# The mask of the last cross attention: 128 partitions with identity weights in place of a product of one row

**Trace summary.** One profiled execution on the slowest core, in us unless ns is written; L12 is line 12 of the kernel. 1 busy time (PEld: TensorE's weight loads), 2 busy tenths in 40 slices (PEclk: granted clock), 3 DMA queues, 4 the chain that ended last, 5 costly groups with the idle time before them and its releaser, 6 DMA issues. The chain is left out here.

```text
span 712.1 us, 12199 instructions; the slowest of 8 cores (691.4 to 712.1 us)
## 1 busy us (share of the span) xinstructions
PE 636.2 (89%) x4684; PEld 513.2 (72%) x4684; DVE 458.2 (64%) x893; ACT 334.8 (47%) x647; POOL 265.7 (37%) x227
## 2 busy tenths in 40 slices
PE   6958869996899999989877999996998999989995
PEld 4646659983465555549666999995788999985783
DVE  3476576768698888811556666768658677762347
ACT  4325443344535666565246456642266666531251
POOL 3460050027242233000533579856106889600011
PEclk9859989998899999999979789999799899996598
DMA  8950000000363000000943456572301856300000
GB/s 228 254 166 19 2 0 2 2 1 0 117 218 119 30 31 2 1 1 7 288 74 119 131 167 199 160 226 83 119 2 44 253 164 193 119 0 1 1 1 15
DMA packets 43745, 63.35 MB, mean 89 GB/s; under 512 B 7621, under 2 KB 36136, under 8 KB 43368
## 3 DMA queue, kind: packets, MB, share of 16 engines
q1 hardware_dynamic: 43688, 62.58, 29.5%
HBM read 58.84 MB, written 5.05 MB: 90 GB/s over the span
## 5 line engine op out<-in xcount | busy, mean ns | idle before, releaser
L865 POOL TENSOR_TENSOR f_w1l<-raw,f_w1h 128x512 fp32r<-128x512 f32 x56 | 70.7, 1295 | 75.9 <-ACT f_w1h L837 75.9
L1568 DVE TENSOR_REDUCE self_mp<-ps 128x1 f32<-128x512 f32 x128 | 82.0, 685 | 14.3 <-PE ps L1369 12.7
L909 DVE CAST f_hh<-ps 128x256 fp32r<-128x256 f32 x128 | 53.9, 421 | 51.6 <-ACT ps L853 51.0
L1506 ACT ACTIVATE self_pr<-ps 128x1024 f32<-128x1024 f32 x64 | 65.5, 1024 | 40.9 <-PE ps L1454 40.9
L771 PE MATMUL ps<-f_hh,f_w2h 128*128 128x256 f32 x256 | 75.3, 294 | 8.1 <-DVE f_hl L911 8.1
L871 POOL TENSOR_TENSOR f_w2l<-raw,f_w2h 128x512 fp32r<-128x512 f32 x56 | 71.0, 1296 | 9.8 <-ACT f_w2h L841 9.7
L853 ACT ACTIVATE ps<-ps,vec_sb 128x256 f32<-128x256 f32 x96 | 43.0, 448 | 67.4 <-PE ps L773 67.3
L771 PE MATMUL ps<-f_xh,f_w1h 128*128 128x256 f32 x256 | 74.4, 291 | 0.1
L773 PE MATMUL ps<-f_hh,f_w2l 128*128 128x256 f32 x256 | 74.2, 290 | 0.0
L772 PE MATMUL ps<-f_hl,f_w2h 128*128 128x256 f32 x256 | 74.2, 290 | 0.0
L772 PE MATMUL ps<-f_xl,f_w1h 128*128 128x256 f32 x256 | 74.1, 289 | 0.0
(11 more groups left out here) (343 smaller groups left out, 1466.6 us busy)
## 6 DMA issues: line engine op xcount, KB each, us to landing
raw<-in_f_w SPq DMA_DIRECT2D x38, 1024.0 KB, 8.7
raw<-in_fa_w SPq DMA_DIRECT2D x2, 1024.0 KB, 9.0
self_kh<-self_keys SPq DMA_DIRECT2D x4, 512.0 KB, 4.0
f_gate<-gates SPq DMA_DIRECT2D x2, 1024.0 KB, 6.4
self_kk<-self_keys SPq DMA_DIRECT2D x3, 512.0 KB, 7.2
bias_table<-bias_by_offset SPq DMA_DIRECT2D x2, 616.0 KB, 10.7
x_all<-in_xT SPq DMA_DIRECT2D x2, 512.0 KB, 5.7
square_a_sb<-in_square_a SPq DMA_DIRECT2D x1, 1024.0 KB, 11.5
```

Source lines behind the costliest of these rows:

```text
L865: pool.tensor_tensor(piece1(w1l[:, e % slots], q), piece1(raw1(e), q), piece1(w1h[:, e % slots], q).bitcast(F32), ALU.subtract).then_inc(w ...
L909: dve.tensor_copy(hh[:, f % RING, :], hidden).then_inc(h_high, 1)
L1506: act.activation(pr[:, step % 2, :, :].rearrange("p (a h) q -> p a h q", a=2), m.ps[:, 2 * (step % 2):2 * (step % 2) + 2, :].rearrange("p ...
L1568: dve.tensor_reduce(mp[:, g % 2, i, j, half:half + 1], source, AX, ALU.max).then_inc(misc_free, 1)
```

**Starting point.**

| | before |
|---|---|
| time, median of 3 runs | 711.9 us (708.85 to 714.84) |
| profiled execution, its own time | 713.85 us |
| its span, slowest core (core 2) | 712.1 us |
| spans of cores 0, 1, 3 | 699.2, 699.5, 698.9 us |
| spans of cores 4, 6 | 708.8, 708.5 us |
| spans of cores 5, 7 | 691.4, 692.7 us |
| mean granted TensorE clock, cores 0 to 7 | 0.938, 0.938, 0.912, 0.936, 0.923, 0.949, 0.926, 0.952 |
| busy PE / DVE / ACT / POOL, core 2 | 636.2 / 458.2 / 334.8 / 265.7 us |

**Computes.**

```python
def _L3_xattn_ref(x, context, context_mask, Wq, bq, Wk, bk, Wv, bv, Wp, bp):
    ...
    q = (jnp.einsum('btc,oc->bto', x, Wq) + bq).reshape(B, T, H, D).transpose(0, 2, 1, 3)
    k = (jnp.einsum('bsc,oc->bso', context, Wk) + bk).reshape(B, S, H, D).transpose(0, 2, 1, 3)
    v = (jnp.einsum('bsc,oc->bso', context, Wv) + bv).reshape(B, S, H, D).transpose(0, 2, 1, 3)
    att = jnp.einsum('bhtd,bhsd->bhts', q, k) * (1.0 / jnp.sqrt(jnp.float32(D)))
    mask = context_mask[:, None, None, :]
    att = jnp.where(mask == 0, -jnp.inf, att)
    att = jax.nn.softmax(att, axis=-1)
    ...
    y = jnp.einsum('bhts,bhsd->bhtd', att, v)
```

**Modification.** The row of the mask is loaded to all 128 partitions by a broadcast DMA, `keep` and `low` are computed on 128 partitions, and the second score product takes the identity (128 x 128) as weights and `low` (128 x 308, all rows alike) as the moving operand, in place of one row of ones and one row of `low`. Each query's row of the scores gets the same addend as before. The number of products and of instructions stays the same.

```diff
@@ cross_attention
     if adjust == "keep":
         mask_i, mask_c = small["mask_b"], small["mask_bT"]
-        keep = sb("keep", [1, S2])
-        low = sb("low", [1, 4, S2])
+        keep = sb("keep", [P, S2])
+        low = sb("low", [P, 4, S2])
         keep_c = sb("keep_c", [S2, 1])
...
                 if adjust == "keep":
-                    mm = pe.matmul(to, m.ones[0:1, :], low[:, :, :].rearrange("o h s -> o (h s)"), start=False, stop=True)
+                    mm = pe.matmul(to, m.ident[:, :], low[:, :, :].rearrange("p h s -> p (h s)"), start=False, stop=True)
...
-            dve.tensor_scalar(low[:, :, :], keep[:, :].unsqueeze(1).broadcast_to([1, 4, S2]), -1.0, BIG, ALU.add, ALU.mult).then_inc(adj, 1)
+            dve.tensor_scalar(low[:, :, :], keep[:, :].unsqueeze(1).broadcast_to([P, 4, S2]), -1.0, BIG, ALU.add, ALU.mult).then_inc(adj, 1)
@@ buffers and loads
-            "mask_b": ([1, S2], I32), "mask_bT": ([S2, 1], I32), "rel": ([BUCKETS, 16], F32), "hot": ([BUCKETS, OFFS], F32),
+            "mask_b": ([P, S2], I32), "mask_bT": ([S2, 1], I32), "rel": ([BUCKETS, 16], F32), "hot": ([BUCKETS, OFFS], F32),
...
+                    if name == "mask_b":
+                        source = source.broadcast_to([P, S2])
                     sp.dma_start(buf[:], source).then_inc(small_in, 16)
```

**Estimate beforehand.** TensorE at its lower clock was taken to bound the slowest core in the last cross attention; 16.9 us from the stage and 1 us behind it gave 711.9 - 17.9 = 694.0, plus 1: 695 us, 8 times in 10 between 689 and 704.

**Effect.** Run time went down by 2.7%.

| | before | after |
|---|---|---|
| time, median of 6 runs each | 713.96 us (708.85 to 719.38) | 694.71 us (692.17 to 701.61) |
| profiled execution, its own time | 713.85 us | 693.75 us |
| its span, slowest core (core 2 in both) | 712.1 us | 692.0 us |
| mean granted clock, core 2 | 0.912 | 0.945 |

The ratio is 0.9728, with a 95% interval of 0.9657 to 0.9798: the kernel became 2.7% faster. 695 us was predicted.

What follows compares the result with a forecast made beforehand.

Steps and rivals of the forecast that it cites:

- TensorE bounds the stage and that its clock is the cost: Last cross attention, slowest core: TensorE sets the path, busy throughout, its granted clock falling from 1.00 to 0.50.
- the bias layer shows what the changed stage will be: Layer before, adding its bias by identity: 16.9 us on core 0 against the mask's 33.8 us on core 2; 16.9 us go.
- the projection behind the stage gives back 1 us: Projection after the last cross attention, still at clock 0.50 before the change: an estimated 1 us gained.
- the mask's load to 128 partitions costs nothing: Mask's DMA, made once outside the loop, grows from 0.3 KB to 38.5 KB; counted as 0.
- the identity product costs 5 ns more than the one-row product, so nothing: Mask products of the last cross attention: 5 ns more each at full clock, 16 times, under 0.1 us.
- a fuller use of the array holds the clock up: Mask products, last cross attention: the identity changes how busy the array looks, and so the clock; offered as a thought.
- The strongest way to the other side: Last cross attention: narrow products lower the clock anyway, wider load adds some 1.5 us: 713.4 us; no separate chance given.
- The one microsecond added for clocks that fall elsewhere: Outside the stage, place not named: 1 us added to the 694.0 us sum for clock falls elsewhere.

**Why the prediction was right, and where a step of it missed.**

The main cause of the gain: the product of one row by 308 columns left TensorE at the lower of its two clocks, and the same sum as a product of 128 rows leaves it at the upper one. Before the change the granted clock on the slowest core was 1.00 from 640 to 645 us and 0.50 from about 646 to 680 us, and the stage from the first mask product to the last value product took 33.8 us; after the change the clock is 1.00 and the stage takes 16.9 us. With the one-row product alone put back, and the wide load and wide mask kept, the kernel took 709.73 us, 1.0004 of the time before, with the clock at 0.50 and the stage at 33.8 us on its slowest core. The time is that of the slowest of eight cores, so it is enough that some of them lose the clock.

**That TensorE bounds the stage and that its clock is the cost: right.** The prediction read it from the busy time and the granted clock together: TensorE was busy for 5.00 of 5.00 us while its clock went to 0.50. A busy share alone would have said that nothing is wrong. The three cores whose clock stayed at 0.50 to the end of the stage (33.8, 33.8 and 33.9 us for it) were the three slowest cores. At full clock TensorE no longer bounds all of the stage: after the change the chain of waits runs for 2.4 us of it through VectorE and ScalarE. And the clock is not the whole cost, as the fourth point below shows.

**That the bias layer shows what the changed stage will be: right, to the tenth.** That layer already added its table with the identity, and took 16.9 us on a core with the clock up. The changed mask stage takes 16.8 or 16.9 us on all eight cores. Of all terms of the sum this one carried the forecast. The choice of the core mattered: on cores 1 and 2 of the same execution the bias layer took 17.9 us, as its first products there were still at the lower clock.

**That the projection behind the stage gives back 1 us: right.** The time from the stage to the end went from 34.8 to 33.7 us on the slowest core; on the five cores whose clock was up by then it was 33.7 or 33.8 us already before. That the mask's load to 128 partitions costs nothing is borne out to within 0.4%: with it in place, and the one-row product back, the time was 1.0004 of that before (0.9968 to 1.0040).

**That the identity product costs 5 ns more than the one-row product, so nothing: wrong in sign and size.** The prediction compared the lengths of single records, 417 and 422 ns, and these overlap their neighbours. What counts is how far apart the instructions stand in the chain of waits. In turns of one row and 128 rows they stood 0.36 us apart at full clock, in 128 rows only 0.26 us; a product is two of them, and so each change of form, from one row to 128 or back, cost 0.19 us, 16 changes an estimated 3.0 us. Core 5 shows it without any fall of the clock: its stage went from 19.6 to 16.8 us at a clock of 1.00. So of the 16.9 us that the slowest core gained in the stage, an estimated 2.8 us belong to the changes of form (core 5's difference, which was measured at full clock only), and about 14 us to the clock. The stage came out right all the same because the forecast compared whole stages, and a whole stage holds both. The run with a tiny product of one row and 8 columns behind each mask product of 128 rows bears it out: the clock stayed at 1.00 on all cores and the stage took 20.7 us, 3.8 us more for 8 such products, or 0.48 us each, 0.19 us of it seen as the wait of the wide product behind. The Trainium skill's page "TensorEngine Tiling (Array Packing)", section "Key Properties", says that changing the tiling mode drains TensorE. The trace shows a pause that would fit a drain: the weight load ahead of a one-row product stood idle for 0.42 us before the change, and not at all between products of one form after it. That it is the tiling mode that changes there is not shown by any run.

**That a fuller use of the array holds the clock up: right as far as the number of rows goes.** The prediction only thought so. Four runs bear out that the product's form decides, one row or 128; the one with the product put back is told above. Rows of zeros are enough: with 128 rows of which only one held numbers the kernel took 694.44 us and the clock was 1.00. The pauses are not the cause: the run with the tiny products had them, and a clock of 1.00. The place is not the cause: with a one-row product in the bias layer the clock was at 0.50 there, and that layer's stage took 25.2 to 35.4 us on the eight cores, against 16.8 to 18.2 us with the identity. The Trainium skill's page "TensorE: Matmul & The Clock Gate", Part 1, says that the gate is set by how busy the engine has been. The trace agrees ahead of the bias layer, where core 7 after the change was busy for 0.78 of 5 us and its clock then fell to 0.50. In the mask stage it does not agree if busy is the busy time of the records, which was 5.00 of 5.00 us as the clock fell; that the use of the array is meant is a reading, and not shown.

**The strongest way to the other side, that narrow transposes and value products lower the clock anyway: it did not happen.** The same transposes (77 columns of weights) and value products (77 rows, 32 columns) run at 1.00 on all eight cores after the change, from 630 to 660 us. Before, they ran at 0.50 on the cores where the one-row products had lowered the clock and it had not yet come back.

**The one microsecond added for clocks that fall elsewhere: wrong in sign, and the close total is partly luck.** Ahead of the stage core 2 became 2.1 us faster instead. About 1.5 us of that are a fall of the clock to 0.50 (from 636 to 638 us) that it had there in the profiled execution of before and not in that of after; the other cores reached the stage between 8.9 us earlier and 1.3 us later, with the same TensorE instructions, so nothing shows this to be an effect of the change. Between the medians lie 19.25 us, and 16.9 us were forecast; the median of before had meanwhile risen from 711.9 to 713.96 us with three more executions, and the two differences nearly cancelled.

Some things stay open. Why some cores keep the lower clock to the end of the stage while others get it back sooner (core 0 at 652 to 654 us) or don't lose it (core 5) was not tested; the core alone doesn't decide it, as on one chip the kernel before had cores 2 and 4 among the slowest in one execution (clock 0.929 and 0.927) and cores 5 and 7 in another (0.928 and 0.934). Nor was a product of some number of rows between 1 and 128 tested, or leaving the second product out. The weights and the moving operand got their 128 rows together, so the runs don't say which of the two holds the clock up.

**What to carry to other kernels.**

Read the granted clock beside the busy share: TensorE was busy throughout here and still ran at half its speed, and the record of a product of one row is as long as that of one of 128 (417 and 422 ns). Where products of one row (a bias, a mask) alternate with full ones, as here, put the same addend on 128 partitions, add it with the identity, and look at the clock; here that cost a wider load, which didn't show, and saved the pauses between products of different forms as well. To cost a change of form, compare whole stages or the distances in the chain, not the lengths of single records.

**What the runs showed of the hardware that was not expected.**

- TensorE's clock fell from 1.00 to 0.50 while its records were back to back: 2.00 of 2.00 us busy in every slice from 644 to 680 us on core 2. It stayed at 0.50 through the transposes and value products behind the scores, which leave it at 1.00 when it is up before them.
- Each change between a one-row product and one of 128 rows cost 0.19 us of TensorE at full clock, which no record of a single instruction shows; 8 products of one row and 8 columns cost 3.8 us in all, of which the pauses are a part. The Trainium skill's page "TensorE: Matmul & The Clock Gate", section "Why this matters for your kernels", says that a single product of 32 rows takes as long as one of 128. The records agree, here for one row and 128 (417 and 422 ns); in a stream the distances differ, 0.36 us where the two forms alternate and 0.26 us with 128 rows alone.
- Rows of zeros counted like rows of numbers for the clock: 1.00 on all eight cores from 630 to 660 us with one row of numbers in 128.
